# Nine probability buffers, four of them in the residual's tiles, and a new order of value and denominator visits

**Profiler page.** How to read it: one execution, slowest core, us unless ns; L and a number is a source line. 1 busy time by engine, 2 the same in 40 slices (tenths; PEclk the granted TensorE clock), 3 DMA queues, 4 the chain that set the end, 5 groups by cost and what they waited for, 6 DMA issues and landing times.

```text
span 525.3 us, 6423 instructions; the slowest of 8 cores (522.6 to 525.3 us)
## 1 busy us (share of the span) xinstructions
PE 518.0 (99%) x2229; PEld 322.8 (61%) x2229; DVE 378.8 (72%) x583; ACT 299.2 (57%) x551; POOL 257.3 (49%) x144
## 2 busy tenths in 40 slices
PE   7999999999999999999999999999999999999997
PEld 4478666556655665545788875765566556555465
DVE  5777737886788688849782883688678867984873
ACT  2654569348935884582157646764685569447410
POOL 3720391966298529580062009286808880947000
PEclk9999999999999999999999999999999999999999
DMA  8120010100010100021010001010001000000004
GB/s 229 53 82 0 1 41 21 41 6 15 22 40 11 50 20 1 13 89 41 1 40 1 0 1 40 14 49 1 21 16 45 2 20 22 0 1 20 1 1 160
DMA packets 8960, 16.17 MB, mean 31 GB/s; under 512 B 2144, under 2 KB 5216, under 8 KB 8928
## 3 DMA queue, kind: packets, MB, share of 16 engines
q1 hardware_dynamic: 8784, 15.50, 9.3%
q10 hardware_dynamic: 144, 0.26, 0.1%
HBM read 10.51 MB, written 2.10 MB: 24 GB/s over the span
## 4 chain that ended last, share of the span: by engine, by line
PE 97%; DMA 1%; DVE 1%; issue 0%; POOL 0%; SPq 0%; POOLq 0%
PE bank L1034 32%; PE bank L1221 22%; PE bank L1205 13%; PE bank L1103 13%; PE bank L1211 11%; PE bank L1065 3%; DMA x_res<-x 1%; PE bank L1120 1%; PE bank L1108 0%; PE bank L1128 0%; PE bank L1114 0%; DVE stats L820 0%; PE bank L1143 0%; DVE x_res L872 0%; PE bank L1136 0%
## 5 line engine op out<-in xcount | busy, mean ns | idle before, releaser
L735 ACT ACTIVATE probs<-bank 128x512 f32<-128x512 f32 x256 | 143.8, 599 | 117.9 <-PE bank L1211 116.5
L794 DVE TENSOR_REDUCE mx<-bank 128x1 f32<-128x512 f32 x256 | 161.9, 684 | 35.3 <-PE bank L1103 34.3
L605 POOL TENSOR_TENSOR sum_pool<-sum_pool,probs 128x1024 f32<-128x1024 f32 x68 | 161.9, 2381 | 6.7 <-ACT probs L735 2.2
L1221 PE MATMUL bank<-probs,v_sb 128*64 128x512 f32 x512 | 121.3, 602 | 0.0
L605 POOL TENSOR_TENSOR sum_pool<-sum_dve,probs 128x1024 f32<-128x1024 f32 x14 | 33.4, 2388 | 171.8 <-ACT probs L735 163.4
L1205 PE MATMUL bank<-q_hh,k_lh 128*128 128x512 f32 x256 | 106.0, 414 | 0.0
L1211 PE MATMUL bank<-q_lm,k_h 68*128 68x512 f32 x256 | 101.3, 396 | 0.0
L1103 PE MATMUL bank<-k_lh,q_hh 128*128 128x512 f32 x256 | 90.2, 411 | 0.0
L1221 PEld LDWEIGHTS bank<-probs,v_sb 128*64 128x64 f32 x512 | 32.1, 136 | 61.8 <-issue 44.6
L1205 PEld LDWEIGHTS bank<-q_hh,k_lh 128*128 128x128 f32 x256 | 48.3, 189 | 35.0 <-ACT probs L735 13.4
L1103 PEld LDWEIGHTS bank<-k_lh,q_hh 128*128 128x128 f32 x256 | 46.2, 189 | 32.0 <-issue 11.4
(11 more groups left out here) (81 smaller groups left out, 585.6 us busy)
## 6 DMA issues: line engine op xcount, KB each, us to landing
w_stage<-weights SPq DMA_DIRECT2D x15, 512.0 KB, 3.4
recips<-dens SPq DMA_DIRECT2D x96, 32.0 KB, 1.9
y<-x_res SPq DMA_DIRECT2D x8, 256.0 KB, 2.1
x_res<-x SPq DMA_DIRECT2D x3, 512.0 KB, 9.8
sum_pool<-weights SPq DMA_DIRECT2D x1, 512.0 KB, 12.0
x_res<-x ACTq DMA_DIRECT2D x1, 256.0 KB, 5.5
x_res<-x SPq DMA_DIRECT2D x1, 256.0 KB, 5.3
par<-params SPq DMA_DIRECT2D x1, 28.0 KB, 6.7
```

The costliest lines, as they stand in the source:

```text
L605: gp.tensor_tensor(sum_pool[:, :], (sum_dve if first else sum_pool)[:, :], probs_of(layer, h, tile)[:, :], ALU.add).then_inc(adds_pool, 1)
L735: sc.activation(probs_of(layer, h, j)[:, half_of(n)], bank[SCORE_BANKS[g % 3]][:, :], ACT.Exp, scale=SCALE).then_inc(exps_done, 1)
L794: v.reduce_max(mx[:, t, n:n + 1], ps[:, :], axis=AX.X).then_inc(dve_drained, 1)
L1221: done = mm(o_ps[h % 2][rows_of(half), :], v_sb[:, j, h * D:(h + 1) * D], probs_of(layer, h, j)[:, half_of(half)], start=(j == 0), stop=(j ...
```

**Timings so far.**

| | before |
|---|---|
| median of 3 runs | 530.12 us (528.55 to 602.98) |
| profiled execution, its own time | 527.01 us |
| its span (slowest core, 7) | 525.3 us |
| spans of the 8 cores | 522.6 to 525.3 us |
| PE busy | 518.0 us (99%) |
| DVE busy | 378.8 us (72%) |
| ACT busy | 299.2 us (57%) |
| POOL busy | 257.3 us (49%) |
| chain that ended last, share of PE | 97% |

**Reference program.**

```python
def layer(x, norm_w, norm_b, qkv_w, qkv_b, proj_w, proj_b):   # x: 8 x 512 x 32 x 32, fp32
    h = group_norm(x, norm_w, norm_b)                          # 32 groups
    q, k, v = split(einsum('bchw,oc->bohw', h, qkv_w) + qkv_b) # 8 heads of 64
    attn = softmax(einsum('bhdi,bhdj->bhij', q * 64 ** -0.5, k))
    out = einsum('bhij,bhdj->bhdi', attn, v)
    return x + einsum('bchw,oc->bohw', out, proj_w) + proj_b
```

**Modification.** Probability buffers become nine: the five of before ("near") and the four tiles of `x_res`. A table gives each step the buffer whose last user is oldest; the last head uses the near ones only. After the last use of a tile of `x_res` in a layer it is fetched back from DRAM: from `x` in the first layer, and in the second from `y`, into which the first layer's result is saved when its residuals are done. The residual waits for the fetch, and the exponentials into such a tile wait for the save. The value visits of the last head are at steps 1 and 5, and the last three tiles follow in the output projection. In even heads the denominators of the head before move from the end of step 2 to the end of step 1, right behind a value visit.

```diff
-PROBS = 5
+PROBS, NEAR = 9, 5
+def probs_table():
+    last, table = {b: -PROBS + b for b in range(PROBS)}, []
+    for step in range(HEADS * JT):
+        places = range(PROBS if step < LAST * JT else NEAR)
+        b = min(places, key=lambda place: last[place])
+        last[b] = step
+        table.append(b)
+    return table
+PROBS_PLACE = probs_table()
...
-EVEN_STEPS = ['MM,,,', 'MM,,M,', 'M,M,M,D', ',MM,M,', ',,,', 'MM,M,,M', 'M,,,R', ',,R,']
+EVEN_STEPS = ['MM,,,', 'MM,,M,D', 'M,M,M,', ',MM,M,', ',,,', 'MM,M,,M', 'M,,,R', ',,R,']
...
-LAST_VALUES_AT = (1, 3, 5, 7)
+LAST_VALUES_AT = (1, 5)
...
         def probs_of(layer, h, j):
-            return probs[(steps(layer, h, j) - 1) % PROBS]
+            b = place_of(h, j)
+            return probs[b] if b < NEAR else x_res[:, b - NEAR, :]
...
+            def x_again(layer, kt):
+                if kt < PROBS - NEAR:
+                    user = last_user(layer, NEAR + kt)
+                    sp.wait_ge(values_used, user)
+                    who, tile = summed_by(*divmod((user - 1) % (HEADS * JT), JT))
+                    sp.wait_ge(adds_dve if who == "dve" else adds_pool, adds_upto(who, layer, (user - 1) % (HEADS * JT) // JT, tile))
+                    sp.dma_start(x_res[:, kt, :], (x if layer == 0 else y)[kt * P:(kt + 1) * P, :]).then_inc(x_back[kt], 16)
...
                 ahead(CHUNKS + WV0)
+                for kt in range(KT):
+                    x_again(layer, kt)
                 ahead(CHUNKS + WV1)
+                if layer + 1 < LAYERS:
+                    for i, (m, n) in enumerate(OUT_ITEMS):
+                        sp.wait_ge(outs_drained, len(OUT_ITEMS) * layer + i + 1)
+                        sp.dma_start(y[m * P:(m + 1) * P, half_of(n)], x_res[:, m, half_of(n)]).then_inc(x_saved, 16)
...
             def exp(layer, h, j, n):
-                before = steps(layer, h, j) - PROBS
+                before = user_ahead(layer, h, j)
+                if n == 0 and place_of(h, j) >= NEAR:
+                    act.wait_ge(h_whole_dve, KT)
+                    if layer > 0:
+                        act.wait_ge(x_saved, 16 * len(OUT_ITEMS) * layer)
...
             def residual(layer, m, n):
                 dve.wait_ge(outs_filled, layer * len(OUT_ITEMS) + OUT_ITEMS.index((m, n)) + 1)
+                if m < PROBS - NEAR:
+                    dve.wait_ge(x_back[m], 16 * (layer + 1))
...
                 out_part(layer, *AHEAD[0], most)
-                values(layer, LAST, JT - 1)
+                for hh, tile in VALUES_LEFT:
+                    values(layer, hh, tile)
                 out_part(layer, *AHEAD[1], most)
```

More of the change, by code:

```diff
@@ L226, in value_steps @@
             due.append((h, j))
-    return at
-VALUES_OF = value_steps()
+    return at, due
+VALUES_OF, VALUES_LEFT = value_steps()
 SPLIT_AT = {(0, 3): QK1, (1, 3): QK2, (3, 3): QK3, (4, 2): WO0, (5, 3): WO1,
@@ L339, in build @@
         k_h1 = [sb(f"k_h1{i}", [D + MT, T], F32R) for i in range(3)]
-        probs = [sb(f"probs{i}", [P, T]) for i in range(PROBS)]
+        probs = [sb(f"probs{i}", [P, T]) for i in range(NEAR)]
         sum_dve = sb("sum_dve", [P, T])
@@ L378, in build @@
         stored = sem("stored")
+        x_saved = sem("x_saved")
+        x_back = [sem(f"x_back{i}") for i in range(KT)]
         filled_act, filled_dve = sem("filled_for_act"), sem("filled_for_dve")
@@ L454, in steps, with place_of, user_ahead, last_user @@
             return (layer * HEADS + h) * JT + j + 1
+        def place_of(h, j):
+            return PROBS_PLACE[h * JT + j]
         def probs_of(layer, h, j):
-            return probs[(steps(layer, h, j) - 1) % PROBS]
+            b = place_of(h, j)
+            return probs[b] if b < NEAR else x_res[:, b - NEAR, :]
+        def user_ahead(layer, h, j):
+            b, g = place_of(h, j), h * JT + j
+            mine = [layer * HEADS * JT + i for i in range(g) if PROBS_PLACE[i] == b]
+            if not mine and layer > 0:
+                mine = [i for i in range(HEADS * JT) if PROBS_PLACE[i] == b]
+            return mine[-1] + 1 if mine else 0
+        def last_user(layer, b):
+            return layer * HEADS * JT + max(i for i, place in enumerate(PROBS_PLACE) if place == b) + 1
         def h_lo_ready(layer, kt, n):
```

**Predicted.** TensorE was taken to bound the kernel nearly everywhere. From about 529.3 us, about 2.0 us (perhaps 2.5) of saved switches against 0.5 us of waiting, net 1.5 us, gave 527.8 us, range 525.3 to 530.0.

**Outcome.** Run time stayed within half a per cent, down by 0.24%.

| | before | after |
|---|---|---|
| median of the runs | 527.56 us (526.15 to 602.98) | 526.27 us (524.92 to 528.21) |
| ratio of the undisturbed runs, 95% interval | | 0.9976 [0.9965, 0.9986] |
| span of the profiled execution's slowest core | 525.3 us | 524.1 us |
| PE busy | 518.0 us | 515.7 us |
| HBM read / written | 10.51 / 2.10 MB | 14.71 / 4.19 MB |

1.5 us were forecast.

A forecast was written before the change was run, and what follows sets the result against it.

The forecast's parts named there:

- TensorE bounds nearly everywhere, and the extra buffers buy nothing: Whole kernel: TensorE busy 99% of the span, 97% of the chain; extra probability buffers alone gain nothing, their DMA queues nearly empty.
- Ten switches go, each worth about 0.2 us, 2.0 us: Four value visits in last heads go, six denominator visits join value visits: about 2.0 us gained, perhaps 2.5 us.
- The earlier denominators need not wait for GpSimd: Even heads: GpSimd's last addition ends at 158.84 us, the value visit before the denominators at 160.41 us, so no wait.
- 0.5 us of waiting in the last heads, from eight score halves in a row on ScalarE: Last heads without step 3's visit: score halves take 0.47 us on TensorE, 0.52 us on ScalarE; 0.5 us lost, both layers.
- the feared way to a kernel 2 us slower: Bunched scores outrun three banks, ScalarE idles through four-tile visits: 1.9 us back per last head, near 531 us; no separate chance.

**Why the prediction was right in its total, and where its steps missed.**

The kernel went from 527.56 to 526.27 us, ratio 0.9976 [0.9965, 0.9986]. The main cause is the denominators of heads 1, 3 and 5: put right behind a value visit they spare TensorE one change between full-width and narrow outputs in each of six heads, 0.22 us each (19.59 to 19.37 us), 1.3 us in all. With this part alone the kernel took 525.74 us against 527.08 us, ratio 0.9976 [0.9962, 0.9991]. The rest of the change nets a small loss: 0.3 us by the stretches, and with the last heads' new visits alone the kernel took 528.41 us against 527.08 us, ratio 1.0022 [0.9998, 1.0045].

- **"TensorE bounds nearly everywhere, and the extra buffers buy nothing": right.** With the nine buffers, the refetch and the saves alone the ratio was 0.9998 [0.9979, 1.0016], and every head kept its length. The row that said so was ScalarE's idle time before the exponentials, 116.5 of 117.9 us for TensorE and none that mattered for a buffer.
- **"Ten switches go, each worth about 0.2 us, 2.0 us": right in kind, too small in size.** A denominators' visit that joins a value visit gave 0.22 us, as said. A value visit that vanishes gave more: two fewer made the second layer's last head 0.69 us shorter, 0.35 us each. The estimate counted the steps in and out (0.33 us where 0.23 is the pace) and left out that a short visit is dearer per record: one of 4 records lasts 1.01 us and one of 8 lasts 1.87 us, so a further 4 records cost 0.86 us and 0.15 us is a fixed part. Ten switches would have been worth 6 x 0.22 + 4 x 0.35 = 2.7 us, and with the wait below taken away the stretches did shorten by 1.3 us and twice by 0.7 us. The Trainium skill, "TensorEngine Tiling (Array Packing)", Key Properties, says that a change of tiling mode drains TensorE; the trace agrees so far as each such step takes longer, 0.33 us in place of 0.23 us; that a drain is the reason is not shown here.
- **"The earlier denominators need not wait for GpSimd": right.** Its last addition ended 1.3 us before they began in head 4 of the first layer, and all six heads got the same 0.22 us.
- **"0.5 us of waiting in the last heads, from eight score halves in a row on ScalarE": the step that failed.** ScalarE cost nothing: the second layer's last head got the full 0.69 us, although ScalarE idled 3.62 us through its long value visit. So the feared way to a kernel 2 us slower, in which that idle time comes back, did not open either. The wait was another one, and larger. Moving a two-tile visit behind the first item of the output projection brought that item forward, into PSUM bank W0, which VectorE's reciprocal of head 6's denominators still read: TensorE waited 1.41 us in the first layer, and that head took 23.80 us, 1.7 us more than the 22.12 us of the second layer (matmuls behind the wait start later too: the second one came 0.34 us after the first, where 0.23 us is the pace). On two of eight cores the clock fell behind the wait, for 1.6 us more. With the projection's first item in another bank the head took 22.13 us and the kernel 524.34 us against 527.08 us, ratio 0.9955 [0.9943, 0.9967].
- **What made the reciprocal late** did not show in the rows of the second layer on which the prediction rested, and it counted the first layer's weight split only as work beside ScalarE's exponentials. In the first layer VectorE's two `o_low` instructions, which write the low part of the projection's input ahead of the reciprocal, run while GpSimd splits weights: 3.46 us in place of 1.41 us. With that split moved three steps on they took 1.41 us, the wait was gone and the head took 22.10 us. The Trainium skill, "SBUF — State Buffer", Who interferes with whom, says that a VectorE instruction with two SBUF inputs contends with a GpSimd instruction that reads SBUF; the trace agrees, as both are slowed (GpSimd's two subtractions 3.57 us in place of 2.54 us). The four together took 4.12 us, little more than the 1.41 + 2.54 = 3.95 us that they take alone, one after the other.

So it is luck that a forecast of 1.5 us meets 1.3 us measured: there are two errors of opposite sign, a gain of 2.7 us taken for 2.0, and a loss of 1.7 us, or 3.2 us on a core whose clock fell, taken for 0.5. Summed by stretches, 1.3 + 0.7 - 1.0 = 1.0 us is what a core without the fall of the clock gains; the interval of the measured gain, 0.7 to 1.9 us, holds it. The time itself, 526.27 us, lies 1.5 us under the forecast 527.8 us, since that was counted from 529.3 us, the middle of two runs of the kernel before, whose median in 22 runs is 527.56 us.

**What to carry to other kernels.**

When work is moved behind something else, look at what now comes earlier: list the buffers and banks that it claims, and compare the time at which each is released with the new time of the claim. Slack of less than the shift is a wait: here 0.8 us of slack stood against 2.3 us, as the projection began 17.25 us into the last head before and 14.97 us into it with a free bank. Renaming a bank can be the whole cure. And where a program runs twice, read the rows of both passes: the two last heads had the same matmuls, and only one of them had a neighbour on GpSimd that cost VectorE 2 us.

**What the runs showed of the hardware.**

TensorE's clock can fall behind a short wait. After the 1.41 us without work, two of the eight cores went on at half speed, and the other six at full speed after the same wait. Stretches of the slowest core and of one without the fall (columns: from:to, length, busy time and count of PE, PEld, DVE, ACT and POOL, granted clock, DMA share, GB/s):

```profile
239.50:240.90 1.40, 0.01 (x1) 0.00 (x0) 1.37 (x1) 0.69 (x2) 0.00 (x0) 1.00 0.00 0
241.30:244.20 2.90, 2.90 (x8) 2.25 (x7) 2.80 (x4) 0.00 (x0) 0.00 (x0) 0.50 0.00 0
```

```profile
239.60:240.90 1.30, 0.00 (x0) 0.00 (x0) 1.29 (x1) 0.64 (x2) 0.00 (x0) 1.00 0.00 0
241.30:244.20 2.90, 2.90 (x15) 1.72 (x15) 2.80 (x4) 0.00 (x0) 0.00 (x0) 1.00 0.00 0
```

A granted clock of 0.50 is the 1.2 GHz level, 1.00 the 2.4 GHz level: the first nine matmuls of the projection came up to 0.43 us apart in place of 0.23, and the head lasted 25.35 us in place of 23.80. With the visits alone the same wait of 1.4 us was there on all eight cores and one of them fell. The time is that of the slowest core, so a wait of TensorE that is the same on all cores can cost the kernel more than its length.
